# Normalising attention after the value product instead of before it, in a fused two-attention block

## Chip, cores, metric

One NeuronCore of one Trainium2 chip runs the whole program. The metric is the device time of one execution in microseconds, as a median over runs. Inputs and outputs are fp32 in HBM.

## The reference

For each of 16 batch elements the reference computes a transformer block on `x` of 256 tokens by 256 channels, with a condition vector and a context of 256 tokens by 192 channels. Two attentions of 16 heads of width 64 follow one another, self and cross, each added to `x`, and then a feed-forward layer with GELU:

```python
def _attn(xq, ctx, wq, wkv, wo, bo):
    q = _heads(xq @ wq)
    k, v = jnp.split(ctx @ wkv, 2, axis=-1)
    k = _heads(k); v = _heads(v)
    q = _rope(q, sq, cq); k = _rope(k, sk, ck)
    sim = jnp.einsum('bhnd,bhmd->bhnm', q, k) * DH ** (-0.5)
    a = jax.nn.softmax(sim, axis=-1)
    o = jnp.einsum('bhnm,bhmd->bhnd', a, v)
    ...
    return o @ wo + bo
attn_in = _adaln(x, cond, ...)
x = _attn(attn_in, attn_in, sa_wq, ...) + x
cross_in = _adaln(x, cond, ...)
x = _attn(cross_in, _ln(context, ...), ca_wq, ...) + x
h = jax.nn.gelu(_adaln(x, cond, ...) @ ff_w1 + ff_b1, approximate=False)
x = h @ ff_w2 + ff_b2 + x
```

## The kernel before, in words

**Tiling.** Two batch elements are in work at a time (`SLOTS`), in eight iterations (`ITERS`). One loop body has four passes (`PASSES`, L55): an attention of one slot each, self or cross. A pass works through eight pairs of heads (`PAIRS`), one per step, so a body has 32 steps; two pairs make a quad. There are 256 pairs in all. While one pass does its attention, the same steps also make queries, keys and values of the next pass ("unit", "v"), the output projection of the pass before ("wo"), layer norms, and the feed-forward layer ("hidden", "out"). fp32 products run as three fp16 matmuls of high and low halves (`product`, L1102), so every operand of such a product is split into a high half (a cast) and a low half (value minus high).

**Order of the work.** It is written out by hand: `PAIR_TIME` (L68), `QUAD_TIME`, `UNIT_TIME` and the other tables give each part a moment in steps after the step of its pair. `make_schedule` (L90) sorts all parts by that moment, and each engine, and SP's queue, walks the same list in order and does the parts that are its own. A number thus sets only which part stands ahead of which in an engine's order; semaphores do the rest. A moment of 1.19 for a pair means that the part stands in the next step.

**One pair.** TensorE computes scores into one of two PSUM buffers of two banks (`score`, L1217). It first waits until the low half of the pair two before has been written, since that frees the buffer (L1223). VectorE takes the row maximum (`row_max`, L813; 1024 columns: two heads by two query tiles by 256 keys). ScalarE takes the exponentials in place, four instructions of 256 columns with a sum each, and scales the sums by 1/1024 (`exponentials`, L924). VectorE takes the reciprocal (`row_inverse`, L819). ScalarE writes the normalised high half in four instructions (`split_high`, L939), each with its own column of inverses:

```python
for a in range(2 * TT):
    last = nc.scalar.activation(probs_16[j][:, 0, a * N:(a + 1) * N], ps_scores[j][:, a * N:(a + 1) * N],
                                ACT.Copy, scale=row_inv[:, j, a:a + 1])
```

VectorE writes the low half, again in four instructions (`split_low`, L824). SP issues one DMA transpose of the 128 by 2048 fp16 tile (`turn`, L496), which puts keys on the partitions, and TensorE multiplies by the values into `ps_o` (`values`, L1233, "pv"). In `ps_o` the head channels are on the partitions and the queries on the columns; a quad fills its 512 columns. After each quad ScalarE writes the output's high half from `ps_o` (`o_high`, L1005) and VectorE the low half (`o_low`, L805). "pv" of the next quad waits for that low half (L1241), and so does "wo" (L1167).

**Other users of the queues.** SP issues, besides the transposes, two 128 KB DMAs per step that swap neighbouring rows for the rotary embedding (L534, L535), and the loads of inputs. GpSimd adds the swapped half (L656), and makes the layer norm's `x_hat`, the halves of the values (L593, L601) and of the hidden activations (L622, L624).

## Time and profile before

| | |
|---|---|
| Time, median of 3 runs | 1653.65 us (1652.25 to 1655.14) |
| Profiled execution's own time | 1652.59 us |
| Its span, first to last instruction | 1650.8 us |
| Mean granted TensorE clock | 0.971 of full |

All durations come from the one profiled execution. PE is TensorE's matmuls, PEld its weight loads, DVE VectorE, ACT ScalarE, POOL GpSimd, and SPq SP's queue. A name such as `ps_scores<-k_T,q_T` is output<-inputs; L numbers are lines of the kernel. In a list of waits, "A <- B" is idle time of A that ended when B was done. A matmul's recorded duration includes its way through the array, so matmuls overlap.

### The profile page before, as it was taken

How to read it: one execution, taken by the hardware profiler on the slowest of the kernel's cores; microseconds unless marked ns; L12 is line 12 of the kernel's file. 1: busy time of each engine (PE TensorE's matmuls, PEld its weight loads, DVE VectorE, ACT ScalarE, POOL GpSimd, SP SyncE). 2: the span in 40 equal slices, each digit the busy share in tenths (PEclk: the TensorE clock that was granted, in tenths of full speed). 3: DMA queues.
4: the chain of work that ended last, by engine and by line, in shares of the span. 5: the costliest groups of instructions: out<-in, count | busy, mean ns of one | idle time of the engine just before them, and what ended most of it. 6: DMA issues, size and time to landing. Idle time of an engine off the chain costs nothing. (4 is left out here: it accounts for less than half of the span.)

```text
span 1650.8 us, 39983 instructions
## 1 busy us (share of the span) xinstructions
PE 1417.0 (86%) x12130; PEld 1000.1 (61%) x12130; DVE 1308.2 (79%) x2651; ACT 1303.7 (79%) x3992; POOL 956.2 (58%) x935
## 2 busy tenths in 40 slices
PE   3667899899998989999898989999898999997765
PEld 2445566666676666666576666666576666765544
DVE  3677897888889787888879788898879798897461
ACT  2656889797888979798888979888898989888382
POOL 2517466666657567565656656565666756554523
PEclk9779999999999999999999999999999999999887
DMA  5574866766667666766667666676666677666341
GB/s 205 134 175 106 157 143 138 149 136 154 136 141 148 144 143 135 152 140 147 136 145 143 134 145 144 146 143 140 146 137 150 129 159 147 136 149 108 83 90 32
DMA packets 592790, 228.04 MB, mean 138 GB/s; under 512 B 541872, under 2 KB 558272, under 8 KB 592064
## 3 DMA queue, kind: packets, MB, share of 16 engines
q1 hardware_dynamic: 587792, 220.29, 61.9%
q10 hardware_dynamic: 4784, 5.13, 1.0%
q8 instruction: 107, 1.75, 0.4%
q14 instruction: 107, 0.88, 0.2%
HBM read 19.82 MB, written 4.19 MB: 15 GB/s over the span
## 5 line engine op out<-in xcount | busy, mean ns | idle before, releaser
L932 ACT ACTIVATE ps_scores<-ps_scores,neg_max 128x256 f32<-128x256 f32 x1024 | 459.7, 455 | 81.5 <-DVE neg_max L816 80.8
L945 ACT ACTIVATE probs<-ps_scores,row_inv 128x256 f16<-128x256 f32 x1024 | 400.4, 478 | 112.1 <-DVE row_inv L822 98.8
L830 DVE SCALAR_TENSOR_TENSOR probs<-ps_scores,row_inv,probs 128x256 f16<-128x256 f32 x1024 | 423.0, 475 | 30.3 <-ACT probs L945 26.2
L1229 PE MATMUL ps_scores<-k_T,q_T 64*128 64x256 f32 x2048 | 300.6, 409 | 122.0 <-DVE probs L830 110.7
L816 DVE TENSOR_REDUCE neg_max<-ps_scores 128x4 f32<-128x1024 f32 x256 | 310.9, 1215 | 8.6 <-PE ps_scores L1229 8.6
L1229 PEld LDWEIGHTS ps_scores<-k_T,q_T 64*128 64x128 f32 x2048 | 185.2, 190 | 181.1 <-DVE probs L830 100.5
L778 DVE TENSOR_TENSOR x_cos<-bank,rope 128x512 f32<-128x512 f32 x256 | 176.5, 689 | 80.5 <-PE bank L1105 33.1
L1249 PE MATMUL ps_o<-turned_space,v 128*64 128x256 f16 x3072 | 225.2, 284 | 16.6 <-DMA turned_space<-probs 7.6
L641 POOL TENSOR_TENSOR rstd<-var_eps,minus_half 128x2 f32<-128x2 f32 x64 | 45.6, 712 | 310.2 <-DVE var_eps L755 199.0
L656 POOL TENSOR_TENSOR k_T<-x_cos,swap 128x512 f32<-128x512 f32 x128 | 162.5, 1269 | 104.7 <-DMA swap<-x_sin 103.2
L932 ACT ACTIVATION_READ_ACCUMULATOR ps_scores<-ps_scores,neg_max 128x1 f32 x1024 | 219.1, 214 | 0.0
L1249 PEld LDWEIGHTS ps_o<-turned_space,v 128*64 128x64 f16 x3072 | 152.5, 112 | 106.3 <-issue 89.4
L656 POOL TENSOR_TENSOR q_T<-x_cos,swap 128x512 f32<-128x512 f32 x128 | 162.4, 1268 | 67.8 <-DMA swap<-x_sin 65.4
L778 DVE TENSOR_TENSOR x_sin<-bank,rope 128x512 f32<-128x512 f32 x256 | 174.2, 681 | 0.0
L822 DVE RECIPROCAL row_inv<-row_sum 128x4 f32<-128x4 f32 x256 | 44.9, 175 | 140.9 <-ACT row_sum L936 133.0
L601 POOL TENSOR_TENSOR v<-v_whole,v 128x512 f16<-128x512 f32 x128 | 147.4, 1157 | 0.1
L954 ACT ACTIVATE v_whole<-bank 128x512 f32<-128x512 f32 x128 | 73.2, 596 | 46.4 <-PE bank L1105 34.5
L593 POOL CAST v<-v_whole 128x512 f16<-128x512 f32 x128 | 78.1, 610 | 52.1 <-ACT v_whole L954 52.1
L1011 ACT ACTIVATE o_parts<-ps_o 128x512 f16<-128x512 f32 x128 | 79.0, 617 | 28.5 <-PE ps_o L1249 28.5
L1105 PE MATMUL bank<-w_high,h_space 128*128 128x256 f16 x512 | 91.4, 277 | 6.8 <-POOL h_space L624 6.0
L1105 PE MATMUL bank<-ff_T_high,w_high 128*128 128x256 f16 x256 | 71.6, 280 | 27.5 <-ACT h_whole L1001 21.4
L1105 PE MATMUL bank<-w_ca_o_high,o_parts 128*128 128x256 f16 x512 | 90.2, 275 | 1.6 <-DVE o_parts L810 1.5
(126 smaller groups left out, 3233.2 us busy)
## 6 DMA issues: line engine op xcount, KB each, us to landing
swap<-x_sin SPq DMA_DIRECT2D x512, 128.0 KB, 2.4
x_in<-in_x SPq DMA_DIRECT2D x16, 256.0 KB, 2.7
turned_space<-probs SPq DMA_TRANSPOSE x256, 4.4
out<-x_res ACTq DMA_DIRECT2D x16, 256.0 KB, 4.2
c_in<-in_ctx SPq DMA_DIRECT2D x16, 192.0 KB, 2.5
v<-in_L_xcond_sa_wq SPq DMA_DIRECT2D x1, 1024.0 KB, 10.1
h_space<-in_L_xcond_sa_wkv SPq DMA_DIRECT2D x1, 1024.0 KB, 12.1
turned_space<-in_L_xcond_sa_wkv SPq DMA_DIRECT2D x1, 1024.0 KB, 14.0
```

Of the source, the lines that this page charges most:

```text
L593: nc.gpsimd.tensor_copy(v[n % 2][:, 0, tt, half * CHUNK:(half + 1) * CHUNK], v_whole[:, V_ORDER.index(x) % 2, :]).then_inc(v_high_made, 1)
L601: nc.gpsimd.tensor_tensor(out=low, in0=v_whole[:, V_ORDER.index(x) % 2, :], in1=high, op=ALU.subtract).then_inc(v_ready, 1)
L656: nc.gpsimd.tensor_tensor(out=qk_T[part][:, 2 * u:2 * u + 2, :].rearrange("p a n -> p (a n)"), in0=x_cos[c % COS_SLOTS][:], in1=swap[c % S ...
L778: last = nc.vector.tensor_tensor(out=dst[:].rearrange("p (a n) -> p a n", a=2), in0=src, in1=table[part].unsqueeze(1).broadcast_to([P, 2, ...
L816: nc.vector.tensor_reduce(out=neg_max[:, g % NP, :], in_=ps_scores[g % 2][:].rearrange("p (a m) -> p a m", m=N), axis=AX.X, op=ALU.max, ne ...
L830: last = nc.vector.scalar_tensor_tensor(out=probs_16[j][:, 1, a * N:(a + 1) * N], in0=ps_scores[j][:, a * N:(a + 1) * N], scalar=row_inv[: ...
L932: last = nc.scalar.activation(block, block, ACT.Exp, bias=neg_max[:, j, a:a + 1], accum_out=row_sum[:, j, a:a + 1])
L945: last = nc.scalar.activation(probs_16[j][:, 0, a * N:(a + 1) * N], ps_scores[j][:, a * N:(a + 1) * N], ACT.Copy, scale=row_inv[:, j, a:a ...
L1011: nc.scalar.activation(o_T[0][:, 2 * q:2 * q + 2, :].rearrange("p a n -> p (a n)"), ps_o[:], ACT.Copy, scale=1.0 / P_SCALE).then_inc(o_hig ...
L1105: mm = nc.tensor.matmul(dst, stationary[a], moving[b], start=first and i == 0, stop=last and i == len(TERMS) - 1)
L1229: last = nc.tensor.matmul(ps_scores[g % 2][:, at:at + N], q[rows, s, tt * P:(tt + 1) * P], k[rows, s, :], start=True, stop=True)
L1249: last = nc.tensor.matmul(ps_o[rows, col:col + N], v[n % 2][:, vi, m, head:head + DH], p_T[pi][:, i, :, m, :], start=m == 0 and j == 0, st ...
```

## The change

The probabilities stay unnormalised: high and low halves are of 1024 times the exponential, and each is one instruction of 1024 columns. The sums of a quad's two pairs (eight columns) are gathered, and the scaling of the sums goes. Once per quad VectorE takes eight reciprocals and transposes a tile of 128 by 32 in 32 by 32 blocks, so that queries lie along the columns. SP writes that tile to a small HBM tensor and, when it has landed, reads it back with two DMAs that repeat it on 64 partitions each (`inv_wide`, 128 by 512). VectorE multiplies `ps_o` by it into `o_whole` (fp32, two buffers); ScalarE's high half reads `o_whole`, and the low half is now GpSimd's. "pv" of the next quad waits for `o_made` (the product) in place of the low half. The tables of moments are written anew; in SP's order "turn" goes from 1.19 to 2.14.

```diff
-PAIR_TIME = {"step": 0, "max": 0.24, "exp": 0.61, "recip": 1.11, "probs high": 1.03, "probs low": 1.31, "turn": 1.19,
-             "pv": 3.04}
-QUAD_TIME = {"o high": 3.08, "o low": 3.45}
-UNIT_TIME = {"unit": 0.98, "parts": 1.2, "rope add": 3.48}
+PAIR_TIME = {"step": 0, "max": 0.25, "exp": 0.61, "probs high": 1.023, "probs low": 1.29, "turn": 2.14, "pv": 3.25}
+QUAD_TIME = {"o high": 3.81, "o low": 4.09, "turn inverse": 1.82, "spread inverse": 2.27, "o whole": 3.58,
+             "inverse": 1.24, "inverse blocks": 1.56}
+UNIT_TIME = {"unit": 0.75, "parts": 1.21, "rope add": 2.86}
...
-EVEN_TIME = {"wo": [1.69, 3.43], "ln": 0, "ff": 3, "v": [4.62, 4.88, 6.69, 6.99], "hidden": [7.27, 7.93, 8.07, 8.64],
-             "out": [9.46, 10.53], "store": 11.37}
-ODD_TIME = {"wo": [3.82, 4.52], "ctx": 0, "ln": 4.26, "v": [4.68, 5.75, 7.02, 7.77]}
+EVEN_TIME = {"wo": [1.62, 3.4], "ln": 0.25, "ff": 3.36, "v": [3.89, 4.02, 6.66, 9.46], "hidden": [7.27, 8.05, 8.99,
+             9.07], "out": [9.44, 10.83], "store": 11.57}
+ODD_TIME = {"wo": [3.51, 4.56], "ctx": 0.04, "ln": 4.46, "v": [4.9, 5.98, 6.81, 7.75]}
...
+            def turn_inverse(b, quad):
+                j = quad % 2
+                sp.wait_ge(inv_in_blocks, quad_no(b, quad))
+                sp.wait_ge(o_made, quad_no(b, quad - 2))
+                sp.dma_start(inv_row[j].rearrange("r (g n) -> g r n", n=32), inv_blocks[:]).then_inc(inv_turned[j], 16)
+            def spread_inverse(b, quad):
+                j = quad % 2
+                sp.wait_ge(inv_turned[j], inv_dma(b, quad, 1))
+                rows = inv_row[j][0:4 * TT, :].rearrange("(s i t) n -> i s (t n)", s=2, i=2)
+                for i in range(2):
+                    sp.dma_start(inv_wide[j][i * DH:(i + 1) * DH].rearrange("p (s n) -> p s n", s=2),
+                                 rows[i].unsqueeze(0).broadcast_to([DH, 2, N])).then_inc(inv_spread[j], 16)
...
+            def o_low(b, quad):
+                pool.wait_ge(o_high_made, quad_no(b, quad))
+                nc.gpsimd.tensor_tensor(out=low, in0=o_whole[quad % 2][:], in1=high,
+                                        op=ALU.subtract).then_inc(o_T_ready, 1)
...
+            def normalise(b, quad):
+                dve.wait_ge(pv_made, pair(b, 2 * quad + 1))
+                dve.wait_ge(inv_spread[j], inv_dma(b, quad, 2))
+                dve.wait_ge(o_T_ready, quad_no(b, quad - 2))
+                nc.vector.scalar_tensor_tensor(out=o_whole[j][:], in0=ps_o[:], scalar=1.0 / P_SCALE, in1=inv_wide[j][:],
+                                               op0=ALU.mult, op1=ALU.mult).then_inc(o_made, 1)
...
+            def row_inverse(b, quad):
+                dve.wait_ge(probs_made, pair(b, 2 * quad + 1))
+                dve.wait_ge(inv_in_blocks, quad_no(b, quad - 1))
+                nc.vector.reciprocal(row_inv[:, 0:4 * TT], row_sum[:, j, :]).then_inc(inv_made, 1)
+            def inverse_in_blocks(b, quad):
+                dve.wait_ge(inv_made, quad_no(b, quad))
+                dve.wait_ge(inv_turned[(quad - 1) % 2], inv_dma(b, quad - 1, 1))
+                nc.vector.transpose(inv_blocks[:], row_inv[:]).then_inc(inv_in_blocks, 1)
...
-                for a in range(2 * TT):
-                    last = nc.vector.scalar_tensor_tensor(
-                        out=probs_16[j][:, 1, a * N:(a + 1) * N], in0=ps_scores[j][:, a * N:(a + 1) * N],
-                        scalar=row_inv[:, j, a:a + 1], in1=probs_16[j][:, 0, a * N:(a + 1) * N], op0=ALU.mult,
-                        op1=ALU.subtract)
+                nc.vector.scalar_tensor_tensor(out=probs_16[j][:, 1, :], in0=ps_scores[j][:], scalar=P_SCALE,
+                                               in1=probs_16[j][:, 0, :], op0=ALU.mult,
+                                               op1=ALU.subtract).then_inc(probs_low, 1)
...
-                nc.scalar.activation(row_sum[:, j, :], row_sum[:, j, :], ACT.Copy,
-                                     scale=1.0 / P_SCALE).then_inc(sum_scaled, 1)
-                act.wait_ge(inv_made, pair(b, g))
-                for a in range(2 * TT):
-                    last = nc.scalar.activation(probs_16[j][:, 0, a * N:(a + 1) * N], ps_scores[j][:, a * N:(a + 1) * N],
-                                                ACT.Copy, scale=row_inv[:, j, a:a + 1])
+                nc.scalar.activation(probs_16[j][:, 0, :], ps_scores[j][:], ACT.Copy,
+                                     scale=P_SCALE).then_inc(probs_high, 1)
...
-                act.wait_ge(pv_made, pair(b, 2 * quad + 1))
+                act.wait_ge(o_made, quad_no(b, quad))
...
-                    pe.wait_ge(o_T_ready, quad_no(b, g // 2 - 1))
+                    pe.wait_ge(o_made, quad_no(b, g // 2 - 1))
```

## Rows read from the trace of the kernel before

**Rows 1.** The page: busy us, share of the span, instructions, by engine.
```profile
PE 1417.0 (86%) x12130; PEld 1000.1 (61%) x12130; DVE 1308.2 (79%) x2651; ACT 1303.7 (79%) x3992; POOL 956.2 (58%) x935
```

**Rows 2.** Windows: stretch, its length, busy us (instructions) by engine, clock, DMA share, GB/s.
```profile
0.00:200.00 200.00, 128.15 (x906) 87.76 (x908) 133.45 (x244) 111.80 (x310) 85.47 (x83) 0.87 0.61 154
200.00:1500.00 1300.00, 1187.80 (x10450) 841.58 (x10444) 1103.70 (x2266) 1112.17 (x3446) 819.49 (x802) 1.00 0.67 143
1500.00:1651.00 151.00, 101.00 (x780) 70.74 (x780) 71.04 (x142) 79.70 (x239) 51.23 (x51) 0.85 0.37 74
```

**Rows 3.** DMA issues, 200 to 1500 us: count, KB each, median us to landing.
```profile
turned_space<-probs SPq DMA_TRANSPOSE x222, 4.4
x_in<-in_x SPq DMA_DIRECT2D x13, 256.0 KB, 2.7
out<-x_res ACTq DMA_DIRECT2D x13, 256.0 KB, 4.8
```

**Rows 4.** Waits of TensorE, 200 to 1500 us: total us, times, longest.
```profile
PE ps_scores L1229 <- DVE probs L830: 62.5, 61, 1.8
PE bank L1105 <- ACT h_whole L1001: 29.0, 41, 1.2
```

**Rows 5.** Timeline, first and last of a burst of twelve matmuls: start, duration (us).
```profile
800.30 0.27 PE L1105 MATMUL bank<-ln_T_high,w_ca_q_high 128*128 128x256 f16 x1
...
801.51 0.27 PE L1105 MATMUL bank<-ln_T_high,w_ca_q_low 128*128 128x256 f16 x1
```

**Rows 6.** Timeline, one pair from its scores to its low half.
```profile
802.89 1.13 PE L1229 MATMUL ps_scores<-k_T,q_T 64*128 64x256 f32 x8 [1.11 <-DVE probs L830]
...
808.48 0.20 ACT L936 ACTIVATE row_sum<-row_sum 128x4 f32<-128x4 f32 x1
...
809.88 0.17 DVE L822 RECIPROCAL row_inv<-row_sum 128x4 f32<-128x4 f32 x1
...
810.09 1.57 ACT L945 ACTIVATE probs<-ps_scores,row_inv 128x256 f16<-128x256 f32 x4 [1.40 <-DVE row_inv L822]
...
812.40 1.65 DVE L830 SCALAR_TENSOR_TENSOR probs<-ps_scores,row_inv,probs 128x256 f16<-128x256 f32 x4
```

**Rows 7.** Lines by form: count, busy us, mean ns, idle before.
```profile
L830 DVE SCALAR_TENSOR_TENSOR probs<-ps_scores,row_inv,probs 128x256 f16<-128x256 f32 x1024 | 423.0, 475 | 30.3 <-ACT probs L945 26.2 <-ACTq L411 3.4
L945 ACT ACTIVATE probs<-ps_scores,row_inv 128x256 f16<-128x256 f32 x1024 | 400.4, 478 | 112.1 <-DVE row_inv L822 98.8 <-issue 12.7 <-DMA turned_space<-probs 0.6
L816 DVE TENSOR_REDUCE neg_max<-ps_scores 128x4 f32<-128x1024 f32 x256 | 310.9, 1215 | 8.6 <-PE ps_scores L1229 8.6
...
L601 POOL TENSOR_TENSOR v<-v_whole,v 128x512 f16<-128x512 f32 x128 | 147.4, 1157 | 0.1
...
L810 DVE SCALAR_TENSOR_TENSOR o_parts<-ps_o,o_parts 128x512 f16<-128x512 f32 x128 | 87.1, 680 | 2.6 <-ACT o_parts L1011 2.5
L1011 ACT ACTIVATE o_parts<-ps_o 128x512 f16<-128x512 f32 x128 | 79.0, 617 | 28.5 <-PE ps_o L1249 28.5
...
L918 ACT ACTIVATE w_sa_q_high<-v 128x2048 f16<-128x2048 f32 x1 | 1.9, 1909 | 10.5 <-DMA v<-in_L_xcond_sa_wq 10.5
```

**Rows 8.** Timeline of SP's queue: start, time to issue (us).
```profile
851.23 1.94 SPq L503 DMA_TRANSPOSE turned_space<-probs  x1
...
854.27 0.82 SPq L535 DMA_DIRECT2D swap<-x_sin  x1
856.38 2.88 SPq L503 DMA_TRANSPOSE turned_space<-probs  x1
...
860.98 0.39 SPq L467 DMA_DIRECT2D x_in<-in_x  x1
```

**Rows 9.** Waits of SP's queue, 200 to 1500 us: total, times, longest.
```profile
SPq L500 <- DVE probs L830: 380.5, 222, 4.2
```

**Rows 10.** Waits of TensorE, 0 to 200 us and 1500 to 1651 us.
```profile
PE ps_scores L1229 <- DVE probs L830: 32.9, 13, 6.4
...
PE ps_scores L1229 <- DVE probs L830: 15.3, 7, 3.4
```

More of the change, by code:

```diff
@@ L177, in offset @@
         return -1
-    if kind in ("o high", "o low"):
+    if kind in QUAD_TIME:
         return PASS_IT[x // (PAIRS // 2)]
@@ L282, in block_kernel @@
         neg_max = sb("neg_max", [P, NP, 2 * TT])
-        row_sum = sb("row_sum", [P, NP, 2 * TT])
-        row_inv = sb("row_inv", [P, NP, 2 * TT])
+        row_sum = sb("row_sum", [P, 2, 4 * TT])
+        row_inv = sb("row_inv", [P, 32])
+        inv_blocks = sb("inv_blocks", [P, 32])
+        inv_row = [nc.dram_tensor(f"inv_row{i}", (32, P), F32, kind="Internal").ap() for i in range(2)]
+        inv_wide = [sb(f"inv_wide{i}", [P, CHUNK]) for i in range(2)]
+        o_whole = [sb(f"o_whole{i}", [P, CHUNK]) for i in range(2)]
         flat_o = o_parts[:].rearrange("p i a n -> p (i a n)").bitcast(F32)
@@ L520, in body @@
                     it = ib + offset(kind, x)
-                    if kind == "split" and isinstance(b, int) and b == 0 and x + 2 < len(SLABS):
+                    if kind == "turn inverse":
+                        what = state(ib, x, QUADS)
+                        if what == "run":
+                            turn_inverse(ib, x)
+                        elif what == "hole":
+                            stand_in(sp, inv_turned[x % 2], inv_dma(ib, x, 1), 16)
+                    elif kind == "spread inverse":
+                        what = state(ib, x, QUADS)
+                        if what == "run":
+                            spread_inverse(ib, x)
+                        elif what == "hole":
+                            stand_in(sp, inv_spread[x % 2], inv_dma(ib, x, 2), 32)
+                    elif kind == "split" and isinstance(b, int) and b == 0 and x + 2 < len(SLABS):
                         sp.wait_ge(w_split, x + 1)
@@ L602, in v_low @@
                                         op=ALU.subtract).then_inc(v_ready, 1)
+            def o_low(b, quad):
+                q = quad % (PAIRS // 2)
+                high, low = [o[:, 2 * q:2 * q + 2, :].rearrange("p a n -> p (a n)") for o in o_T]
+                pool.wait_ge(o_high_made, quad_no(b, quad))
+                nc.gpsimd.tensor_tensor(out=low, in0=o_whole[quad % 2][:], in1=high,
+                                        op=ALU.subtract).then_inc(o_T_ready, 1)
             def layernorm_low(b, x):
@@ L634, in body @@
                     there = exists(ib + offset(kind, x))
-                    if kind == "pow":
+                    if kind == "o low":
+                        what = state(ib, x, QUADS)
+                        if what == "run":
+                            o_low(ib, x)
+                        elif what == "hole":
+                            stand_in(pool, o_T_ready, quad_no(ib, x))
+                    elif kind == "pow":
                         n = NORMS.index(x)
@@ L844, in body @@
                             stand_in(dve, max_made, pair(b, g))
-                        elif kind == "recip" and what == "run":
-                            row_inverse(b, g)
-                        elif kind == "recip" and what == "hole":
-                            stand_in(dve, inv_made, pair(b, g))
                         elif kind == "probs low" and what == "run":
@@ L858, in body @@
                     there = exists(it)
-                    if kind == "o low":
+                    if kind == "inverse":
                         what = state(ib, x, QUADS)
                         if what == "run":
-                            o_low(ib, x)
+                            row_inverse(ib, x)
                         elif what == "hole":
-                            stand_in(dve, o_T_ready, quad_no(ib, x))
+                            stand_in(dve, inv_made, quad_no(ib, x))
+                    elif kind == "inverse blocks":
+                        what = state(ib, x, QUADS)
+                        if what == "run":
+                            inverse_in_blocks(ib, x)
+                        elif what == "hole":
+                            stand_in(dve, inv_in_blocks, quad_no(ib, x))
+                    elif kind == "o whole":
+                        what = state(ib, x, QUADS)
+                        if what == "run":
+                            normalise(ib, x)
+                        elif what == "hole":
+                            stand_in(dve, o_made, quad_no(ib, x))
                     elif kind == "split":
```

50 lines of the change are left out of this document (25 added, 25 removed).

## The prediction

> **What bounds the kernel now.** I read the page's busy shares first [rows 1]: TensorE 86%, VectorE and ScalarE 79%, GpSimd 58%, so no engine is full and none idle. By stretches [rows 2] the middle, 200 to 1500 us, is even: TensorE 1187.8 of 1300 us, VectorE 1103.7, ScalarE 1112.2. It holds 222 DMA transposes [rows 3], one per pair of heads, so a pair takes 1300 / 222 = 5.86 us. Per pair TensorE is busy 5.35 us, VectorE 4.97, ScalarE 5.01, GpSimd 3.69.
>
> What TensorE waits for there [rows 4]: 62.5 us for a pair's scores to get a PSUM buffer back (the low half of the probabilities, L830, is written last), 29.0 us for GELU, little else. So at most about a tenth can be had before TensorE is the bound. That it is really occupied when busy is seen in one burst [rows 5]: twelve matmuls start from 800.30 to 801.51, one per 0.110 us, while each lasts 0.27. The 0.16 us of tail counts as busy wherever a wait follows; a wait that goes gives that back too.
>
> The Trainium skill ("Perfetto Trace Analysis", Identifying the Most-Contended Engine) calls matmul busy time a bad metric, since matmuls are pipelined, and goes by the share of weight loads. By that rule [rows 2], 841.6 / 1300 = 65%, TensorE would have a third to spare; the spacing in [rows 5] speaks against it here, and what the rule would give is a rival below.
>
> The ring behind the wait is in the timeline [rows 6]. One pair: scores at 802.89, then maximum and exponentials, sums scaled at 808.48, inverse at 809.88, high half 810.09, low half 812.40 to 814.05; then TensorE may put the pair two further on into that buffer. That is 11.16 us for two pairs, 5.58 per pair: with two score buffers, nearly the pace. From the end of the scaling, 808.68, to the inverse are 1.2 us in which VectorE does other work of its order (no idle stands before the inverse), and ScalarE idles 1.40 us for it.
>
> **The change, part by part**, per pair, from group means [rows 7].
> - High half: four 256-column instructions, 400.4 / 256 = 1.56 us of ScalarE, become one of 1024. Between 617 ns for 512 columns from PSUM and 1909 for 2048 from SBUF the slope is 0.84 ns a column: 1.05 us. Saved: 0.51.
> - Low half: 423.0 / 256 = 1.65 us of VectorE becomes one of 1024. The output's low half, 512 columns of the same operation, takes 680 ns, and the maximum, 1024 columns from PSUM, 1215: I take 1.22. Saved: 0.43.
> - Sum scaling: 0.20 us of ScalarE [rows 6], gone.
> - Inverse: off the ring. VectorE does 128 instead of 256 (0.17 us each, 22 us fewer) and 128 block transposes of 32 columns, which no row shows: bounds 0.17 us (the inverse's four columns) and 0.48 (256 columns, the low half's); I take 0.2, nearer the small one. Net about zero; if 0.48, VectorE has 0.15 us per pair more, inside its spare.
> - Normalising 512 columns from PSUM takes VectorE the 680 ns that the low half of the output took: zero. It is later on the output path by a spread, and "pv" of the next two pairs waits for it rather than for the low half.
> - Low half of the output: to GpSimd, 1157 ns by its like, 0.58 us per pair; GpSimd goes from 3.69 to 4.27 and stays under the pace. The high half reads SBUF instead: zero. If GpSimd were full, the output projection would wait (rival 2).
>
> So ScalarE loses 0.72 us per pair, VectorE 0.43. The ring loses 808.48 to 810.09 (scaling, inverse, their handshakes and the place in VectorE's order), 1.61 us, and 0.51 and 0.43: 11.16 - 2.55 = 8.6 us for two pairs, 4.3 per pair, under TensorE's 5.35.
>
> **Queues.** SP issues everything in order. One of its pairs [rows 8] runs from the transpose at 851.23 through both swaps to 855.09: 3.9 us; it then waits for the next low half, 380.5 / 222 = 1.7 us per pair [rows 9]. Added per two pairs: one write and two spreads. An HBM load is issued in 0.39 us, a swap in up to 0.82 [rows 8]; I take 0.5, nearer the load since these go by HBM too, with handshakes 1.8 us for the three, 0.9 per pair. SP then has 4.8 us of work in about 5.6. In its order the write stands ahead of the odd pair's transpose and waits for the transposed blocks, which VectorE makes after the low half; so that transpose is some 1 us later, and the spreads push the next by up to 1. "pv" of a pair comes in TensorE's order after the scores of three pairs on, so about 6.6 us after its transpose could start; the transpose lands in 4.4 [rows 3]. About 1 us of cover is left, and where a transpose takes longer to issue, as 2.88 at 856.38 [rows 8], it is gone. The moved "turn" (after the swap of the pair before, not ahead of it) costs nothing: before, it sat waiting for the low half with that swap behind it.
>
> DMA: share 0.67 [rows 2], 3.9 us of all engines per pair, for a 512 KB transpose and two 128 KB swaps. Added per pair: 128 KB of spread and 8 KB of write. Bounds: nothing, and by bytes 136 / 768 of 3.9, 0.7 us. Either fits a 5.6 us pair; I take no cost for the path.
>
> **The sum**, against the profiled execution's 1652.6 us (span 1650.8, 1.8 around it; 1.1 under the median of the runs).
> 1. Middle, scores: 62.5 us in 61 waits and 61 x 0.16 = 10 of tails, 72. I take three quarters: the spare of 5.5 - 4.3 = 1.2 us per pair covers most, but pairs in which VectorE also does statistics or a residual need more. -54; bounds 0 and -72.
> 2. GELU waits: ScalarE is freer, a third of 29: -10; bounds 0 and -36 with tails (41 x 0.16).
> 3. New waits of TensorE, for late transposes, for the normalised output and for GpSimd's low half: bounds 0 and, at 1 us for every third pair, +74. I take +20, nearer none since [rows 4] show no such wait in the middle today.
> 4. Start and end [rows 10]: 32.9 and 15.3 us for the same buffer; weight splitting and the granted clock (mean 0.87 and 0.85 of full there, 1.00 in the middle, [rows 2]) are untouched, so half: -24; bounds 0 and -51 with tails.
>
> -68: 1652.6 - 68 = 1584.6, and 1.1 for the median: **1586 us**, 5.55 us per pair in the middle.
>
> **Rivals.**
> 1. *All these waits go.* -72 - 36 - 51: 1495 with the median's 1.1 (in the other rivals too). For: the ring falls to 4.3. Against: VectorE still needs 4.5 of 5.35 us in a fixed order.
> 2. *GpSimd late.* Output projections, 64 of them, each wait one GpSimd instruction of 1.16 us: +74 instead of +20, 1640. For: in even passes the second projection stands 0.31 of a pair (1.7 us) behind the low half, and the last piece of the values now comes 0.65 of a pair ahead of its use. Against: 1.3 us per pair of spare.
> 3. *SP's queue becomes the bound; slower.* The spreads wait on SP for the write to land in HBM, with the next transposes behind. SP does a transpose and two swaps (3.9 us) meanwhile, so it stands still once landing exceeds that. Stores to HBM land in 4.8 us as a median, loads in 2.7 [rows 3]. With 2 x 3.9 of old work and 1.8 of new, the old pace of 11.7 us for two pairs is passed when it stands 2.1 us: a landing of 6 us. At 7 us two pairs take 12.7, +0.5 x 222 = +110 in the middle, -24 outside: 1740. For: a wait on a DMA inside SP's order is new, and the write is in pieces of 128 bytes, which no row shows. Against: it is 16 KB.
>  The Trainium skill ("DMA: Bandwidth & Descriptors", Rules for kernel authors) says an outermost dimension below 16 confines a DMA to that many engines. The write's target is walked as 4 x 32 x 32, so it would run on four; by the rule it lands later, and no run here shows by how much.
> 4. *TensorE is not the bound* (the rule on weight loads). VectorE is next: 4.97 - 0.43 = 4.54 us; at 95% busy 4.78 per pair, 222 x 1.08 = 240 less: 1414. [Rows 5] speak against it.
> 5. *The wide instructions save nothing*, 1024 columns costing what four of 256 do. Only the 1.61 us of the ring goes: half of the forecast's gain, 1620. The maximum's row speaks against it.
>
> **How the numbers follow.** Forecast 0.58 (about 1530 to 1635). Rival 1: 0.08, rival 2: 0.09, rival 3: 0.14, rival 4: 0.03, rival 5: 0.03; that gains and new waits cancel, 0.05. The range 1510 to 1660 takes in the forecast, rivals 2 and 5 and the cancelling (0.75), the half of rival 1 in which some waits stay, and the quarter of rival 3 in which the write lands at little over 6 us: 0.82. A measurement of this kernel can tell about 0.2% from no change. Faster: 0.58 + 0.08 + 0.09 + 0.03 + 0.03, less 0.02 of rival 2 that ends slower or equal, 0.79; same 0.05; slower 0.16.
>
> **What would show it.** Right: one 1.05 us ScalarE and one 1.22 us VectorE instruction per pair; TensorE's wait for scores in the middle down to about 15 us; TensorE at 95% there; pairs at 5.55 us. Wrong: waits of "pv" on the transposes or the normalised output of more than 40 us; SP standing on the write's landing; the projection waiting for GpSimd; ScalarE's high half over 1.3 us.

## The result, and the profile after

The changed kernel takes 1629.73 us (median of four runs, 1628.91 to 1630.97) against 1654.38 us for the kernel before in the same comparison. The ratio is 0.9851, with a 95% interval from 0.9838 to 0.9865: faster by 24.7 us, where the forecast said 68. The direction was right and the time lies in the range, but only about a third of the forecast gain came. The profiled execution's span is 1629.2 us, 21.6 less than before.

First the page's busy line of the changed kernel, which answers to [rows 1].

```profile
PE 1430.7 (88%) x12130; PEld 1006.2 (62%) x12130; DVE 1196.0 (73%) x1883; ACT 1123.0 (69%) x2968; POOL 1102.1 (68%) x1064
```

VectorE lost 112 us of work and ScalarE 181, GpSimd gained 146, as the change intends. TensorE does the same 12130 matmuls. So the work went where it should; the time didn't follow. The prices of the parts, in the groups of instructions by line and form (count, then busy us, mean ns, idle before):

```profile
L897 DVE SCALAR_TENSOR_TENSOR probs<-ps_scores,probs 128x1024 f16<-128x1024 f32 x256 | 311.6, 1217 | 39.3 <-ACT probs L1015 37.3
...
L1015 ACT ACTIVATE probs<-ps_scores 128x1024 f16<-128x1024 f32 x256 | 262.4, 1025 | 119.1 <-DMA turned_space<-probs 117.2
...
L654 POOL TENSOR_TENSOR o_parts<-o_whole,o_parts 128x512 f16<-128x512 f32 x128 | 148.3, 1159 | 114.3 <-POOLq L424 67.3 <-ACT o_parts L1080 44.1 <-ACTq L424 2.9
...
L870 DVE SCALAR_TENSOR_TENSOR o_whole<-ps_o,inv_wide 128x512 f32<-128x512 f32 x128 | 85.7, 669 | 24.6 <-issue 20.1 <-DMA inv_wide<-inv_row 3.8 <-PE ps_o L1317 0.3
...
L890 DVE STREAM_TRANSPOSE inv_blocks<-row_inv 128x32 f32<-128x32 f32 x128 | 25.9, 202 | 0.3
```

Every instruction costs what was forecast: 1.025 us for the high half (1.05), 1.217 for the low half (1.22), 0.669 for the normalisation (0.68), 0.202 for the block transpose (0.2), 1.159 on GpSimd (1.157). What is new is the idle column of the high half (L1015): before [rows 7], ScalarE waited for the inverse ahead of the high half; now it waits 117 us for a DMA transpose, the one that must have read the buffer of two pairs earlier.

The middle of the changed kernel in the window of [rows 2], with the same columns:

```profile
200.00:1500.00 1300.00, 1219.55 (x10644) 863.34 (x10643) 1025.61 (x1632) 974.58 (x2616) 954.95 (x922) 0.99 0.78 170
```

The DMA share went from 0.67 to 0.78. Matmuls are the measure of progress, since both kernels do the same number. A fixed window doesn't hold the same matmuls in both, and the window of a faster kernel takes in part of its slow end. So here is the stretch from the 907th matmul to the 780th from the end, first of the changed kernel, then of the kernel before (a matmul that crosses an edge is counted on both sides of it):

```profile
204.90:1478.20 1273.30, 1197.37 (x10449) 846.34 (x10443) 1005.21 (x1599) 955.56 (x2561) 943.51 (x912) 0.99 0.78 171
```

```profile
200.00:1502.00 1302.00, 1187.84 (x10451) 841.66 (x10446) 1104.47 (x2268) 1113.89 (x3452) 821.49 (x804) 1.00 0.67 143
```

The middle gained 1302.0 - 1273.3 = 29 us. The span gained 21.6, so start and end together lost 7. In the middle TensorE's idle time fell from 114 to 76 us, but its busy time rose by 9.5 us for the same matmuls, with a granted clock of 0.99 instead of 1.00. In six short places, some 24 us in all, the clock is at 0.50, the lower of its two levels; each begins within about a microsecond of the end of an idle time of TensorE of 1.8 to 3.4 us. One of them:

```profile
411.30:414.60 3.30, 3.30 (x23) 1.86 (x20) 2.15 (x2) 1.86 (x6) 0.61 (x1) 0.50 0.23 49
```

What TensorE waits for in the middle, 200 to 1500 us (total us, times, longest), and then the high half's wait among ScalarE's:

```profile
PE ps_o L1317 <- DMA turned_space<-probs: 49.3, 54, 2.3
PE ps_scores L1297 <- issue: 16.3, 5, 3.4
PE ps_scores L1297 <- DVE probs L897: 8.9, 20, 2.7
PE bank L1173 <- POOL o_parts L654: 1.6, 3, 0.8
```

```profile
ACT probs L1015 <- DMA turned_space<-probs: 91.9, 95, 4.4
```

The wait for scores fell from 62.5 us to 8.9 and the wait for GELU, 29.0 us, is gone [rows 4]. In their place TensorE waits 49.3 us, in 54 pairs, for the transposed probabilities, a wait that had no row before. The 16.3 us put down to "issue", five waits, name no other engine, and their cause stays open. The old bound gave way, and a new one stands next to it.

Who makes the transposes late is seen at SyncE, which issues them. Its waits in the middle, which answer to [rows 9], and some of its queue (start, us to issue), which answers to [rows 8]:

```profile
SPq L575 <- DVE x_sin L837: 14.6, 18, 1.9
...
SPq L523 <- DVE inv_blocks L890: 6.1, 5, 2.7
SPq L513 <- DVE probs L897: 2.8, 3, 1.3
```

```profile
856.40 0.60 SPq L526 DMA_DIRECT2D inv_row<-inv_blocks  x1
857.25 1.76 SPq L516 DMA_TRANSPOSE turned_space<-probs  x1
859.28 0.98 SPq L578 DMA_DIRECT2D swap<-x_sin  x1
860.31 0.59 SPq L579 DMA_DIRECT2D swap<-x_sin  x1
861.01 1.31 SPq L535 DMA_DIRECT2D inv_wide<-inv_row  x2
862.57 3.71 SPq L516 DMA_TRANSPOSE turned_space<-probs  x1
866.53 0.51 SPq L578 DMA_DIRECT2D swap<-x_sin  x1
867.10 0.59 SPq L579 DMA_DIRECT2D swap<-x_sin  x1
867.93 0.59 SPq L526 DMA_DIRECT2D inv_row<-inv_blocks  x1
```

Before, SyncE stood waiting for the low half ahead of every one of 222 transposes, 380.5 us in all. Now it does so three times, 2.8 us in all: data wait for SyncE, not SyncE for data. It never waits for the write to land (no row names it). From the write at 856.40 to the next at 867.93, two pairs, SyncE issues without a gap of half a microsecond, and the transpose that follows a spread takes 3.71 us to issue where the other takes 1.76. Over the middle the median transpose takes 2.40 us to issue, against 1.92 before, while its landing, counted from the start of its issue, moved only from 4.4 us [rows 3] to 4.5. So the transposes are late mainly because SyncE comes to them late. With the handshakes SyncE is occupied 5.40 us of a pair's 5.70 (1230 us over 228 pairs), before 3.78 of 5.86.

### The profile page after: what moved, and what is told of

The parts are those of the page before. It is cut to its first block and busy times, and to the rows that moved or that the text cites. A ratio compares the mean times of both kernels' runs of the same rounds, so it can differ in the third digit from the quotient of the medians.

```text
span 1629.2 us, 39897 instructions
## 1 busy us (share of the span) xinstructions
PE 1430.7 (88%) x12130; PEld 1006.2 (62%) x12130; DVE 1196.0 (73%) x1883; ACT 1123.0 (69%) x2968; POOL 1102.1 (68%) x1064
## 3 DMA queue, kind: packets, MB, share of 16 engines
q10 hardware_dynamic: 4784, 5.13, 1.0%
## 5 line engine op out<-in xcount | busy, mean ns | idle before, releaser
L1015 ACT ACTIVATE probs<-ps_scores 128x1024 f16<-128x1024 f32 x256 | 262.4, 1025 | 119.1 <-DMA turned_space<-probs 117.2
L897 DVE SCALAR_TENSOR_TENSOR probs<-ps_scores,probs 128x1024 f16<-128x1024 f32 x256 | 311.6, 1217 | 39.3 <-ACT probs L1015 37.3
L654 POOL TENSOR_TENSOR o_parts<-o_whole,o_parts 128x512 f16<-128x512 f32 x128 | 148.3, 1159 | 114.3 <-POOLq L424 67.3
L1006 ACT ACTIVATION_READ_ACCUMULATOR ps_scores<-ps_scores,neg_max 128x1 f32 x1024 | 210.0, 205 | 0.0
L860 DVE SCALAR_TENSOR_TENSOR x_res<-bank,x_res 128x512 f32<-128x512 f32 x80 | 55.3, 691 | 139.0 <-PE bank L1173 138.9
L1080 ACT ACTIVATE o_parts<-o_whole 128x512 f16<-128x512 f32 x128 | 81.3, 635 | 58.7 <-DVE o_whole L870 58.1
L870 DVE SCALAR_TENSOR_TENSOR o_whole<-ps_o,inv_wide 128x512 f32<-128x512 f32 x128 | 85.7, 669 | 24.6 <-issue 20.1
L1173 PE MATMUL bank<-w_ca_o_high,o_parts 128*128 128x256 f16 x512 | 94.0, 282 | 7.9 <-POOL o_parts L654 7.8
```

What stands on the lines that cost most here:

```text
L654: nc.gpsimd.tensor_tensor(out=low, in0=o_whole[quad % 2][:], in1=high, op=ALU.subtract).then_inc(o_T_ready, 1)
L870: nc.vector.scalar_tensor_tensor(out=o_whole[j][:], in0=ps_o[:], scalar=1.0 / P_SCALE, in1=inv_wide[j][:], op0=ALU.mult, op1=ALU.mult).the ...
L897: nc.vector.scalar_tensor_tensor(out=probs_16[j][:, 1, :], in0=ps_scores[j][:], scalar=P_SCALE, in1=probs_16[j][:, 0, :], op0=ALU.mult, op ...
L1006: last = nc.scalar.activation(block, block, ACT.Exp, bias=neg_max[:, j, a:a + 1], accum_out=sums[:, a:a + 1])
L1015: nc.scalar.activation(probs_16[j][:, 0, :], ps_scores[j][:], ACT.Copy, scale=P_SCALE).then_inc(probs_high, 1)
L1173: mm = nc.tensor.matmul(dst, stationary[a], moving[b], start=first and i == 0, stop=last and i == len(TERMS) - 1)
```

## The experiments

Each of the twelve kernels was timed in the same rounds as the kernel before, in four groups; times are medians, intervals 95%. Kernels of different groups are compared by their ratios to the kernel before. Three theories stood at first. **S**: SyncE's issuing of three more DMAs is the new bound. **D**: what those DMAs move (bytes or pieces) delays the transposes, whoever issues them. **T**: the change's new moments for the other steps, not its DMAs, hold the gain back. In the later expectations A stands for S, and B for D, split into bytes (B1) and pieces (B2).

### Without the three DMAs

```diff
-                sp.dma_start(inv_row[j].rearrange("r (g n) -> g r n", n=32), inv_blocks[:]).then_inc(inv_turned[j], 16)
+                sp.sem_inc(inv_turned[j], 16)
...
-                for i in range(2):
-                    sp.dma_start(inv_wide[j][i * DH:(i + 1) * DH]...).then_inc(inv_spread[j], 16)
+                sp.sem_inc(inv_spread[j], 32)
```

> The changed kernel without its three DMAs per quad: SP raises their semaphores itself, and the outputs are multiplied by a constant instead of the inverse sums (the inverses are still computed, and not used). Theory S (the changed kernel is bound by the time that SP's queue needs to issue: 5.40 of 5.70 us per pair): SP drops to about 4.0 us per pair, TensorE is the bound again at about 5.45 us, the time is 1565 to 1590 us. Theory D (the bound is the DMA engines' bytes and packets, share 0.78): the same, since both go; this run only gives what the three DMAs cost together. Theory T (the gain was lost to the new order of moments, not to the DMAs): no change, 1625 to 1635 us.

The multiplier keeps a constant here. Measured: 1563.82 us, ratio 0.945 (0.9413 to 0.9487): 66 us below the changed kernel (0.0401 of 1654), and 1 us under the range expected by S and D. The middle of this kernel, the stretch with the same matmuls as above, and TensorE's wait for transposes in the middle:

```profile
200.00:1500.00 1300.00, 1253.10 (x10958) 888.37 (x10955) 1045.48 (x1670) 995.97 (x2684) 985.94 (x954) 0.99 0.71 149
198.80:1416.40 1217.60, 1188.05 (x10449) 843.21 (x10443) 1000.06 (x1599) 948.20 (x2561) 941.22 (x911) 1.00 0.72 153
```

```profile
PE ps_o L1316 <- DMA turned_space<-probs: 3.0, 4, 2.2
```

T falls. The three DMAs cost 66 us, and everything else in the change earns 88.5 us of span (1650.8 - 1562.3). On the same matmuls the middle takes 1217.6 us, 84 less than before, and start and end together 4 less; the DMAs take back 56 us in the middle and 11 outside it. The wait for transposes falls from 49.3 us to 3.0, so this wait is the DMAs' doing. TensorE is busy 1253.1 of 1300 us, 96%: as far as busy time tells, it is the bound without the DMAs.

### A quarter of the spread

```diff
-                    sp.dma_start(inv_wide[j][i * DH:(i + 1) * DH]...
-                                 rows[i].unsqueeze(0).broadcast_to([DH, 2, N]))
+                    sp.dma_start(inv_wide[j][i * DH:i * DH + 16]...
+                                 rows[i].unsqueeze(0).broadcast_to([16, 2, N]))
```

> The changed kernel with each spread on 16 of its 64 partitions, so as many DMAs are issued and a quarter of the spread's bytes and packets move; the other rows of the outputs are multiplied by a constant. Theory S (time to issue): issuing costs nearly as much, under 15 us faster, 1615 to 1630 us. Theory D (bytes and packets): three quarters of 128 KB per pair go, the DMA share falls from 0.78 to about 0.70, and most of what the kernel without the three DMAs gains comes back, 1580 to 1600 us.

Measured: 1592.4 us, ratio 0.9628 (0.959 to 0.9666): 37 of the 66 us come back with as many issues as before. That is D's side; a price that came only with the number of issues would have stayed. The median transpose is issued in 1.94 us again, so less to move also makes SyncE's issuing shorter.

### The spread, then all three, issued by ScalarE

```diff
-                    sp.dma_start(inv_wide[j][i * DH:(i + 1) * DH]...
+                    act.dma_start(inv_wide[j][i * DH:(i + 1) * DH]...
...
-... "turn inverse": 1.82, "spread inverse": 2.27, ...
+... "turn inverse": 1.82, "spread inverse": 2.55, ...
```

> The two spreads are issued from ScalarE's queue instead of SP's, ahead of the exponentials of a step (moment 2.55); the same bytes move. Theory S: SP loses 0.75 us per pair of issuing and its transposes issue faster; ScalarE, which idles for the maximum there, has room: 1580 to 1605 us. Theory D: no change, 1622 to 1635 us.

> All three DMAs of the inverse from ScalarE's queue; the write stands ahead of the output's high half (moment 1.80). Theory S: SP is back at about 3.9 us per pair, 1570 to 1600 us, at or below the run with the spreads alone moved. Theory D: no change, 1622 to 1635 us. If ScalarE's order is hurt by the write's wait for the blocks: above the run with the spreads alone.

Measured: the spread alone from ScalarE 1642.73 us, ratio 0.9921 (0.9883 to 0.9958); all three 1639.59 us, ratio 0.9905 (0.9872 to 0.9939). Both are slower than the changed kernel, and neither theory's number for the first was met. With all three on ScalarE, the longest wait of SyncE, TensorE's wait for transposes, and a wait of ScalarE:

```profile
SPq L513 <- DVE probs L866: 140.2, 133, 5.5
```

```profile
PE ps_o L1317 <- DMA turned_space<-probs: 1.7, 4, 0.6
```

```profile
ACT ps_scores L975 <- issue: 99.6, 54, 3.6
```

SyncE waits for the low half again, 140.2 us: its queue is relieved, to 3.99 us per pair. As many bytes move as in the changed kernel, and yet TensorE's wait for the transposes is all but gone, 1.7 us (23.4 with the spread alone moved). That speaks for the place of the three DMAs in SyncE's queue, and against the moved bytes alone, as what makes the transposes late. It isn't proof, for the low halves come later in this kernel too. The price is paid elsewhere: ScalarE now stands 99.6 us ahead of its exponentials in a row that it didn't have among its waits before. For 57 of these 99.6 us it is issuing DMAs. In 18 of the 54 gaps, 55.3 us with the issuing in them, the write's landing comes in too, for which ScalarE waits ahead of the spreads; as the view of the write says:

```profile
  ACT ps_scores L975: 55.3, 18
```

What is moved still tells on the transposes, whoever issues it. How long they take to issue in the middle (ns: shortest, median, longest), in the changed kernel, without the DMAs, and with all three on ScalarE:

```profile
L516 SPq DMA_TRANSPOSE turned_space<-probs x228: 1637/2399/3798, 199.1 to 1497.3; - x114
```

```profile
L516 SPq DMA_TRANSPOSE turned_space<-probs x233: 1333/1923/3478, 197.4 to 1497.9; - x117
```

```profile
L516 SPq DMA_TRANSPOSE turned_space<-probs x227: 1488/2227/3882, 199.2 to 1496.1; - x114
```

So neither S nor D alone fits, and the issuing has no free place on ScalarE. The Trainium skill ("DMA: Bandwidth & Descriptors", Issuing engines are not separate DMA queues) says that starting DMAs on several engines saves only the time that the sequencer takes to initiate them, usually small beside the DMA. These two runs agree that it brings nothing here, but that time is not small in this kernel.

### Three tiny DMAs

```diff
-                sp.dma_start(inv_row[j].rearrange("r (g n) -> g r n", n=32), inv_blocks[:])
+                sp.dma_start(inv_row[j][0:16, 0:32], inv_blocks[0:16, :])
...
-                    sp.dma_start(inv_wide[j][i * DH:(i + 1) * DH]..., rows[i]...broadcast_to([DH, 2, N]))
+                    sp.dma_start(inv_wide[j][i * DH:i * DH + 16, 0:32],
+                                 inv_row[j][i:i + 1, 0:32].broadcast_to([16, 32]))
```

> The three DMAs of a quad stay in SyncE's order with their waits and their semaphores, but each moves 16 rows of 128 bytes at most instead of 128 x 128 bytes (the write) and 64 x 2048 bytes (each spread); the rest of the multiplier keeps a constant, so the outputs are not normalised by their own sums. Theory A (what costs is that SyncE issues three more DMAs): most of the 66 us that no_inverse_dmas gave back stay lost, 1610 to 1630. Theory B (what costs is what the DMAs move, which the transposes stand behind): close to no_inverse_dmas, 1564 to 1578, transposes issued in a median of 1.92 us again. Quarter_spread left 28 us of the 66: if a quarter of the bytes was 16 of them, the issues are 12, and this kernel gives 1576.

Measured: 1581.43 us, ratio 0.9545 (0.9523 to 0.9567). Three issues, with their waits and almost nothing to move, cost 0.0095 of 1654, 16 us; the other 50 of the 66 go with what is moved. The time lies above B's range (1578) and far under A's: B is near, A falls as the main cause, and the small rest is A's.

### Bytes or pieces: longer rows, 16 bits, and both

```diff
-                sums = row_sum[:, g // 2 % 2, g % 2 * 2 * TT:(g % 2 + 1) * 2 * TT]
+                sums = row_sum[:, g // 2 % 2, :]
...
+                        at = (2 * i + g % 2) * TT + tt
...
-                rows = inv_row[j][0:4 * TT, :].rearrange("(s i t) n -> i s (t n)", s=2, i=2)
+                rows = inv_row[j][0:4 * TT, :].rearrange("(i s t) n -> i (s t n)", s=2, i=2)
```

> Only the order of the eight sums of a quad changes, so that the 512 inverses of one head lie in one row of 2 KB instead of two of 1 KB: the spread moves the same 128 KB for a pair in half as many pieces, with as many issues. Theory B1 (the bytes cost): no change, 1625 to 1634. Theory B2 (the number of pieces costs): about half of the spread's price comes back, 1597 to 1612. Theory A (the issues cost): no change.

```diff
-        row_inv = sb("row_inv", [P, 32])
+        row_inv = sb("row_inv", [P, 32], F16)
...
-        inv_wide = [sb(f"inv_wide{i}", [P, CHUNK]) for i in range(2)]
+        inv_wide = [sb(f"inv_wide{i}", [P, CHUNK], F16) for i in range(2)]
```

> The inverse sums are kept, turned and spread in 16 bits: half the bytes (64 KB for a pair), as many pieces, as many issues. Theory B1 (bytes): quarter_spread took away three quarters of the bytes for 38 us, so a half gives 25, 1600 to 1610. Theory B2 (pieces): no change, 1625 to 1634. Theory A: no change.

> Both at once: 16 bits and one row of 1 KB for each head: half the bytes in half the pieces. Theory B1 (bytes): as half_inverse, 1600 to 1610. Theory B2 (pieces): as long_rows, 1597 to 1612, with half_inverse at no change. If bytes and pieces both cost: below either of the two alone, 1585 to 1600. Theory A: no change, 1625 to 1634.

Measured: longer rows 1620.46 us, ratio 0.9783 (0.9763 to 0.9802); 16 bits 1614.47 us, 0.9757 (0.9737 to 0.9778); both 1607.44 us, 0.9701 (0.9678 to 0.9724). No interval touches that of the changed kernel. The first two lie between the ranges expected; the third lies in those of B1 and B2 and above that for both costing, so the comparison with each other decides. Half the pieces bring 11 us, half the bytes 16, both 25: the two nearly add up, so neither "bytes only" nor "pieces only" stands. Half of everything gives back half of the 50 us.

### One spread instead of two, and the write behind the transpose

```diff
-                for i in range(2):
-                    sp.dma_start(inv_wide[j][i * DH:(i + 1) * DH],
-                                 rows[i].unsqueeze(0).broadcast_to([DH, CHUNK])).then_inc(inv_spread[j], 16)
+                sp.dma_start(inv_wide[j][:], rows.unsqueeze(1).broadcast_to([2, DH, CHUNK])).then_inc(inv_spread[j], 16)
```

> half_long with one spread instead of two, for both heads at once: the same bytes and pieces, two issues for a quad instead of three. If an issue has a price of its own: tiny_dmas lost 18 us against no_inverse_dmas for three, so a third of it comes back, 1597 to 1604. If only bytes and pieces count: no change, 1604 to 1610.

> one_spread with the write moved in SyncE's order from just ahead of a transpose to just behind it (the moment of turn inverse 2.17 instead of 1.82, the turn's being 2.14). If the transpose comes late because the write is issued ahead of it on a queue that is nearly full: every second transpose 0.6 us earlier, 1585 to 1598. If the place in the order doesn't matter: as one_spread within 4 us. Against it: the spread has to wait for the write's landing on SyncE, with less time between them; if that is exposed, 1610 to 1640.

Measured: 1706.87 us, ratio 1.0335 (1.0309 to 1.0361), and 1731.2 us, 1.0475 (1.0436 to 1.0514). Both missed by some 90 us and more, on the slow side. The same bytes in one issue fewer are dear. With the write behind the transpose SyncE stands for its landing, the case that the second expectation named last:

```profile
SPq L532 <- DMA inv_row<-inv_blocks: 29.2, 58, 1.8
```

Now the first of the two kernels. The share of the DMA engines' time that SyncE's queue took in the middle, and the transposes' issues with their median time to landing, for the kernel with two spreads in 16 bits and long rows, then for this one:

```profile
q1 hardware_dynamic: 554758, 201.28, 73.0%
...
turned_space<-probs SPq DMA_TRANSPOSE x230, 4.5
```

```profile
q1 hardware_dynamic: 517752, 190.19, 84.9%
...
turned_space<-probs SPq DMA_TRANSPOSE x215, 5.7
```

About as many packets per pair (2412 and 2408) took more of the engines' time, 5.13 us of a pair instead of 4.13, and the transposes, which move what they always moved, land after 5.7 us instead of 4.5. In SyncE's queue the transpose behind such a spread takes 4.21 us to issue:

```profile
848.00 0.60 SPq L534 DMA_DIRECT2D inv_wide<-inv_row  x1
848.86 4.21 SPq L516 DMA_TRANSPOSE turned_space<-probs  x1
```

The spread itself is issued in 0.60 us, cheaper than two. But SyncE is occupied 5.65 us of a pair instead of 5.17, for the transposes' issue grew by more than the spread's fell: how a DMA is laid out weighs on the transposes behind it. On the same matmuls the middle takes 89 us more (1344.9 against 1255.7 us); 56 of them are idle time of TensorE, 33 its busy time, at a granted clock of 0.97 instead of 0.99. The Trainium skill ("DMA: Bandwidth & Descriptors", Rules for kernel authors) says that an outermost dimension below 16 confines a DMA to at most that many engines; here the source's is 2. The rows agree in direction; how the time lies on single engines no view shows, so this cause is not proved. With this disturbance the two runs say nothing on the price of one issue.

### The three DMAs added to the kernel before

```diff
-QUAD_TIME = {"o high": 3.08, "o low": 3.45}
+QUAD_TIME = {"o high": 3.08, "o low": 3.45, "turn inverse": 1.9, "spread inverse": 2.3}
...
+                sp.wait_ge(inv_spread[j], inv_dma(b, quad - 2, 2))
+                sp.dma_start(inv_row[j].rearrange("r (g n) -> g r n", n=32), inv_blocks[:])...
...
+                sp.wait_ge(inv_turned[j], inv_dma(b, quad, 1))
+                for i in range(2):
+                    sp.dma_start(inv_wide[j][i * DH:(i + 1) * DH]...
```

> The kernel before, unchanged in what it computes, with the three DMAs of each quad added to SyncE's order (the write of a constant block and the two spreads of it, of the same sizes as in the changed kernel, waiting only on each other); nobody reads what they bring. In the kernel before SyncE stood 380 us of 1300 waiting on the low half, against some 240 us that the three issues take in the changed kernel. Theory C (the DMAs cost what the rest of the kernel leaves uncovered: they became dear because everything else became shorter): little, 1650 to 1675. Theory D (they delay the transposes by what they move, in whatever kernel they stand): the 66 us that no_inverse_dmas showed, or most of them, 1695 to 1725.

Measured: 1703.46 us, ratio 1.0299 (1.0272 to 1.0327): 49 us slower for DMAs that nobody waits for. Its stretch with the same matmuls, SyncE's longest wait in the middle, and TensorE's there for the scores and for the transposes:

```profile
202.10:1552.80 1350.70, 1205.15 (x10448) 849.49 (x10444) 1105.38 (x2269) 1114.95 (x3453) 822.60 (x805) 0.99 0.75 161
```

```profile
SPq L509 <- DVE probs L870: 104.9, 98, 3.5
```

```profile
PE ps_scores L1269 <- DVE probs L870: 76.9, 64, 3.2
...
PE ps_o L1289 <- DMA turned_space<-probs: 13.0, 8, 2.7
```

This is D's side, at three quarters of its price. The loss is nearly all in this stretch: TensorE is idle 31 us longer than before, and busy 17 us longer, at a granted clock of 0.99 instead of 1.00. The 380.5 us in which SyncE waited [rows 9] are no cover: they were spread over all 222 transposes, 1.7 us for each, and what is added comes in lumps. Now only 98 of 214 transposes are issued by a SyncE that had to wait for its data; the rest come late by what stood ahead of them.

### The spread ahead of the swaps

```diff
-... "turn inverse": 1.82, "spread inverse": 2.27, ...
+... "turn inverse": 1.82, "spread inverse": 2.18, ...
```

> half_long with the two spreads moved in SyncE's order from behind the two swaps to ahead of them, directly behind a transpose (the moment of spread inverse 2.18 instead of 2.27; the swaps stand at 0.21), so that the next transpose follows two swaps instead of a spread. If a transpose is late because it is issued right behind a spread: its issue falls from a median of 1.98 us (3 us and more behind a spread) to some 1.9 to 2.0 throughout, 1590 to 1601. If only the sum of what is moved counts, whatever the order: 1603 to 1612.

Measured: 1602.44 us, ratio 0.9688 (0.9662 to 0.9714), beside 0.9701 (0.9678 to 0.9724) for the same kernel with the old place. The intervals overlap nearly whole: no difference can be told, and the time lies between the two expectations. From its queue:

```profile
851.91 1.42 SPq L535 DMA_DIRECT2D inv_wide<-inv_row  x2
853.59 0.49 SPq L578 DMA_DIRECT2D swap<-x_sin  x1
854.14 0.59 SPq L579 DMA_DIRECT2D swap<-x_sin  x1
854.99 2.33 SPq L516 DMA_TRANSPOSE turned_space<-probs  x1
...
859.00 0.59 SPq L526 DMA_DIRECT2D inv_row<-inv_blocks  x1
859.84 2.87 SPq L516 DMA_TRANSPOSE turned_space<-probs  x1
```

With two swaps between them the transpose behind the spread takes 2.33 us, and the next, behind the small write, 2.87: the long issue isn't a matter of the neighbour alone.

### The prices side by side

The price is the ratio less 0.945, times 1654 us; the interval of the kernel without the DMAs, about 6 us to either side, is common to all. DMA time is the share of the queue of SyncE in the middle times 1300 us over the pairs in it; SyncE's time is its issuing and the gaps under half a microsecond, over the same pairs. The last column is TensorE's wait for the transposes in the middle.

| kernel | price, us | DMA engines, us per pair | SyncE, us per pair | wait for transposes, us |
|---|---|---|---|---|
| no DMAs | 0 | 3.84 | 3.65 | 3.0 |
| three tiny | 16 | 3.87 | 4.8 | 12.4 |
| quarter of the spread | 29 | 4.02 | 5.05 | 17.0 |
| 16 bits and long rows | 42 | 4.13 | 5.2 | 36.9 |
| 16 bits | 51 | 4.11 | 5.25 | 38.2 |
| long rows | 55 | 4.33 | 5.3 | 40.5 |
| the change | 66 | 4.34 | 5.4 | 49.3 |
| one spread, 16 bits, long rows | 146 | 5.13 | 5.7 | 78.8 |

In these rows, which all issue on SyncE, the price rises with SyncE's time and with the wait without a reversal, and with the engines' time but for one (4.13 and 4.11). Shown by the runs: the price, that it goes by bytes, by pieces and by issues, and that on SyncE it is paid for the greater part as late transposes. The two kernels that issue on ScalarE aren't rows of the table: at prices of 78 and 75 us SyncE takes 4.61 and 3.99 us per pair, and the wait is 23.4 and 1.7 us. The reading that fits all of this is that SyncE's queue is where they meet: what a DMA moves lengthens the issue of the transposes, and the issue of each DMA is added on top. It is argued, not proved: the kernels that relieved SyncE loaded ScalarE instead (GpSimd's queue was not tried), so no run shows the gain of a relieved queue by itself.

## Why the prediction was wrong, and where it was right

**The step that failed is term 3**, and in it the line on DMA: "Bounds: nothing, and by bytes 136 / 768 of 3.9, 0.7 us. Either fits a 5.6 us pair; I take no cost for the path." The three DMAs cost 67 us of span where term 3 took 20 for all new waits together: 56 us in the middle and 11 at start and end. Of the 56, 46 are idle time of TensorE, about as much as its wait for transposes grew (3.0 to 49.3 us); the other 9 are busy time, at a granted clock of 0.99 instead of 1.00. Over 256 pairs the 67 us are 0.26 us per pair, between the two bounds; the DMA engines' time per pair rose by 0.50 us (4.34 - 3.84). The reason given for zero, that it fits the pair, was the error: a transfer doesn't have to overfill the pair to cost something. It only has to make the transpose late, and a transpose had little cover. The prediction said so itself one paragraph earlier, "About 1 us of cover is left", and "where a transpose takes longer to issue ... it is gone", and then sized the wait from its absence in [rows 4].

**SyncE's time.** The forecast was 4.8 us of work in about 5.6. Measured: 5.40 in 5.70. The three issues were sized at 0.9 us per pair with their handshakes. In the middle the write and the spreads take 67 and 170 us, 1.04 per pair by themselves, with the handshakes more; what was missing is that the transposes' own issue grew by 0.4 us, 2.00 to 2.37 as means. The estimate of the moved parts held all old issue times fixed.

**Start and end, term 4, failed too.** -24 forecast, +7 measured, and only -4 without the DMAs. In the first 200 us the wait for scores fell as forecast, from 32.9 us [rows 10] to 8.7 (10.1 without the DMAs). But a wait for transposes came that was 2.0 us before; here of the changed kernel, then of the one without the DMAs:

```profile
PE ps_o L1317 <- DMA turned_space<-probs: 23.1, 12, 4.6
```

```profile
PE ps_o L1316 <- DMA turned_space<-probs: 12.1, 5, 4.7
```

Term 4 counted the wait that goes and none that comes.

**Ring, waits and engines, terms 1 and 2: right in kind.** In the kernel without the DMAs TensorE's idle time on the same matmuls falls from 114 to 30 us. Of its waits in that stretch, 198.8 to 1416.4 us, the longest and the one for scores:

```profile
PE ps_scores L1296 <- POOL k_T L714: 10.1, 5, 2.3
...
PE ps_scores L1296 <- DVE probs L896: 5.1, 15, 0.8
```

The wait for scores falls from 62.5 us to 5.1, by 57 where term 1 took 54. The wait for GELU is gone, 29 us where term 2 took 10. The tails didn't come back: TensorE is busy 1188 us in both. In all the middle gives 84 us for the 64 of terms 1 and 2.

**Luck.** The forecast gains without the new waits were 54 + 10 + 24 = 88 us, and the kernel without the DMAs has 88.5 us of span. That these agree is luck: the middle gave 20 more and start and end 20 less. That the time lies in the range says little, as the range reached past no change at all.

**Signs named ahead.** The instruction prices and the scores' wait (15 us said, 8.9 found) came out right. TensorE at 95% did not: 1219.55 / 1300 is 94%, and 96% only without the DMAs; pairs take 5.70 us, not 5.55. Of the signs against, one is there: "pv" waits on the transposes for more than 40 us (49.3).

**Rivals.** Rival 3 had the right engine and the wrong cause: SyncE's queue fills, but in the changed kernel no row has it standing on the write's landing, and the price was below the gain, so the sign didn't turn. The write itself is cheap but for its issue: with a quarter of the spread and the whole write 29 us remain, and 16 for the issues with a quarter of the other 50 make 28.5. Rival 2, GpSimd late: TensorE waits 1.6 us for it. Rival 5, wide instructions that save nothing: 1.025 us against 1.56 denies it. Rival 4, TensorE not the bound: in the kernel without the DMAs TensorE is busy 96% while its weight loads fill 888 / 1300 = 68%, and its idle time is down to 30 of 1217.6 us. By the Trainium skill's rule on weight loads ("Perfetto Trace Analysis", Identifying the Most-Contended Engine) a third would still be spare. The matmul spacing of [rows 5] was the better guide, though no run here went past that point. Rival 1, all waits gone, asked for 1495 us and isn't reached even without the DMAs.

**Better than both kernels** is the change with the inverse kept in 16 bits and each head's 512 inverses in one row: 1607.44 us, or 1602.44 with the spread ahead of the swaps, which can't be told apart. It computes the same as the changed kernel but for the rounding of the inverse sums.

## What to carry to other kernels

When a change frees an engine by adding DMAs, price the DMAs on the queue they share with the transfer that the critical engine waits for: how much later that transfer becomes, not whether the added bytes fit the period. A queue that shows waits ahead of every transfer isn't spare in lumps: 380 us of waits did not cover 208 us of issues, and the kernel got 49 us slower. Compare stretches that hold the same work, not the same microseconds, when a faster kernel's end slides into the window. If such a DMA must stay, halve its bytes and halve its pieces: each gave back its own part here.

## What was not expected of the hardware

The time that SyncE takes to issue a DMA isn't a constant of that DMA. A transpose takes 1.76 us in one place and 3.71 behind a spread; the median was 1.92 without the DMAs, 1.94 with a quarter of the spread, 2.40 with all of it, and 2.23 with all of it issued by ScalarE.

One DMA was dearer than two for the same bytes: transposes landed after 5.7 us instead of 4.5, and the kernel lost 105 us by the ratios (1.0335 against 0.9701), about a third of it as busy time of TensorE at a lower clock, with an outermost dimension of the source of 2 in the one and 64 in each of the two.
